# The first graph layer's dense planes, built in two passes instead of one

## The chip, the cores and the metric

The kernel runs on one core of a Trainium2 chip. The time is the device time of one execution in microseconds; three runs of the kernel before gave 6562.38, 6569.89 and 6572.55, median 6569.89.

## What is computed

A graph has 3125 nodes of 128 features and 100000 edges, sorted by destination. Four graph layers follow each other; the change touches only what the first prepares. The lines of the reference that matter:

```python
# layer 0: softmax over the edges that leave a node, then a weighted sum into the destinations
e = beta[0] * edge_weight
seg_max = jax.ops.segment_max(e, src, num_segments=n)
ex = jnp.exp(e - seg_max[src])
seg_sum = jax.ops.segment_sum(ex, src, num_segments=n)
p = ex / seg_sum[src]
h = jax.ops.segment_sum(norm_h[src] * p[:, None], dst, num_segments=n)
# layer 1 (attention) needs, for each pair of nodes, how many edges join them; layer 2 (GCN) their summed weight
```

The kernel turns the edge list into dense matrices of 3200 x 3200 numbers, three of them, called planes here: the summed weight (plane 0), the count with one added on the diagonal (plane 1), and the summed share `ex` (plane 2). The layers then multiply by strips of these planes.

## The kernel before

Nodes are cut into 25 tiles of 128. A **cell** is a pair of tiles (destination, source), 625 in all, destination first. Edges are sorted into cells, and each cell is filled up to whole **chunks** of 128 edges, at least one. There is room for `NCH` = 1408 chunks, 11 **blocks** of 128; those that no edge needs stand at the end and are blank.

- `cells` (L249) works out where each chunk goes and starts the sort: GpSimd scatters records (source, destination, weight) to DRAM, one indirect DMA (L307, then L517 in `sort_edges`) per pair of an edge chunk and a tile, 806 in all.
- `source_tops` (L530) runs beside the scatter. SyncE waits until the records of a block have landed, reads them (L577), `prep` on VectorE makes bit planes of them, they go through DRAM, and TensorE multiplies them by a code of the partitions (L706). Each product of 8 chunks tells which edges have which source, and VectorE reduces it to a maximum (L666). I call such a product a look. The two last, blank blocks come first (`ORDER`), the last two full ones wait for the whole scatter. Once the rest is in, `tops_of` reduces over tiles (L650, L651). TensorE turns the records upright, ScalarE copies them to `ends_col` and `w_col` (L683, L684).
- `edge_shares` (L719) makes `share_col`, one number per edge.
- `dense` (L793) runs over the 1408 chunks, 8 to a **turn**, 176 turns. VectorE builds the one-hot of the destinations and of the sources (L855, L856) and multiplies the first by weight and by share (L858, L859). TensorE multiplies the sources' one-hot with the three planes side by side, 384 columns (L898), adding into one of 8 PSUM banks, one per cell. When two cells are complete ScalarE copies them out (L834), puts zeros or the identity back (L843), and SyncE stores them (L813). The ring of one-hots has three turns: VectorE waits for the products of three turns before (L854). All three wait only on each other.
- `l0_sum` reads plane 2, `gat_layer` plane 1, `gcn_layer` plane 0.

Each engine runs its own list in order. Indirect DMAs are issued by GpSimd, whose descriptors it writes itself.

Of the kernel before, what the change touches and what calls it, by code (L numbers as in the profile page):

```python
# [248 lines left out]
def cells(nc, m):  # L249

    with phase(nc) as (sb, ps, sem, block_):
# [12 lines left out]
        end, end_i = sb("end", [NT, NT]), sb("end_i", [NT, NT], I32)  # L264
        spread_base = sb("spread_base", [NT, NT, NT])
# [45 lines left out]
        def _(sp):  # L311
# [25 lines left out]
            sp.wait_ge(ends_out, 16)  # L337
# [5 lines left out]
        def _(dve):  # L343
# [39 lines left out]
            step(v.tensor_tensor(base[:, :], base[:, :], psum[0:NT, 2, 0:1].to_broadcast([NT, NT]), ALU.add))  # L383
            step(v.tensor_tensor(end[:, :], base[:, :], chunks[:, :], ALU.add))
# [10 lines left out]
            step(v.tensor_scalar(cell[:, :], cell[:, :], -1.0, None, ALU.add))  # L395
# [74 lines left out]
        def _(pe):  # L470
# [10 lines left out]
            nc.tensor.matmul(psum[0:NT, 2, 0:1], later[0:NT, 0:NT], upto[:, NT - 1:NT], start=True, stop=True).then_inc(summed, 1)  # L481
# [40 lines left out]

def source_tops(nc, m):

    RANGES = [(0, (KB - 4) * P), ((KB - 4) * P, (KB - 2) * P), ((KB - 2) * P, NCH)]
    ORDER = [KB - 2, KB - 1, *range(KB - 2)]
    with phase(nc) as (sb, ps, sem, block_):
# [9 lines left out]
        seg, seg_row, of_tile = sb("seg", [P, 3, NT]), sb("seg_row", [NT, P]), sb("of_tile", [NT, NCH])  # L537
        all_rest, all_back = dump, tile_row
        last_tile, tile_all_i, tile_all = sb("last_tile", [KB, 1]), sb("tile_all_i", [KB, NPP], I32), sb("tile_all", [KB, NPP])
        below, until, until_i, until_row = sb("below", [KB, NPP]), sb("until", [KB, 1]), sb("until_i", [KB, 1], I32), sb("until_row", [1, KB], I32)  # L540
        used_i, used, first, blank = sb("used_i", [KB, 1], I32), sb("used", [KB, 1]), sb("first", [KB, 1]), sb("blank", [KB, 1])
        psum = ps("alike", [P, 3, 8, P])
        tp = ps("tp", [P, 2, 512])
        moved = [sem(f"moved{g}", True) for g in range(R)]
        landed, made, tables_in, until_ready, until_out, until_in, rows_in0, rows_in1, prepped, stored, coded, code_turned = (
            sem(n) for n in ("landed", "made", "tables_in", "until_ready", "until_out", "until_in", "rows_in0", "rows_in1", "prepped", "stored", "coded", "code_turned"))
        rows_in, part_in = [rows_in0, rows_in1], [sem("part_in0"), sem("part_in1")]
        tiles_in, turned, copied, laid, peaked, seg_ready, seg_turned, seg_laid, spread, d_ = (
            sem(n) for n in ("tiles_in", "turned", "copied", "laid", "peaked", "seg_ready", "seg_turned", "seg_laid", "spread", "d"))
        block = block_()  # L550
        per_part = PART // 8

        @block.gpsimd
        def _(pool):
# [1382 lines left out]
```

## Time and profile before

| | |
|---|---|
| median of three runs | 6569.89 us |
| span of the profiled execution | 6569.3 us |
| scatter, with the looks beside it | about 265 to 1320 us |
| shares | about 1320 to 1455 us |
| `dense`, first to last matmul | 1464.5 to 2430.4 us |
| TensorE busy over the span | 4443.9 us (68%) |
| VectorE busy | 3983.6 us (61%) |
| ScalarE busy | 1581.7 us (24%) |
| GpSimd busy | 1580.0 us (24%) |

### The profile page before, as it was taken

How to read it: one execution, taken by the hardware profiler on the slowest of the kernel's cores; microseconds unless marked ns; L12 is line 12 of the kernel's file. 1: busy time of each engine (PE TensorE's matmuls, PEld its weight loads, DVE VectorE, ACT ScalarE, POOL GpSimd, SP SyncE). 2: the span in 40 equal slices, each digit the busy share in tenths (PEclk: the TensorE clock that was granted, in tenths of full speed). 3: DMA queues.
4: the chain of work that ended last, by engine and by line, in shares of the span. 5: the costliest groups of instructions: out<-in, count | busy, mean ns of one | idle time of the engine just before them, and what ended most of it. 6: DMA issues, size and time to landing. Idle time of an engine off the chain costs nothing. (4 is left out here: it accounts for less than half of the span.)

```text
span 6569.3 us, 52785 instructions
## 1 busy us (share of the span) xinstructions
PE 4443.9 (68%) x15998; PEld 2526.9 (38%) x15998; DVE 3983.6 (61%) x4424; ACT 1581.7 (24%) x1860; POOL 1580.0 (24%) x1634
## 2 busy tenths in 40 slices
PE   3611202249998998998888799788878887444443
PEld 1100000035554554895333289333334443333333
DVE  6621213879887876888999999899980010111112
ACT  0100000002689301444555410345540003000000
POOL 1677777300000000000000000000000002777776
PEclk9999999999999999557999955899999998555555
DMA  3100101072578316453333366233326656222222
GB/s 59 20 14 11 17 10 19 18 283 69 150 205 238 89 59 213 143 163 104 113 113 113 98 199 177 83 109 113 113 91 257 250 225 182 52 53 53 53 53 57
DMA packets 624212, 729.36 MB, mean 111 GB/s; under 512 B 96362, under 2 KB 556424, under 8 KB 604726
## 3 DMA queue, kind: packets, MB, share of 16 engines
q1 hardware_dynamic: 571812, 669.98, 33.2%
q0 software_dynamic: 52144, 56.00, 3.7%
q8 instruction: 158, 2.59, 0.2%
q14 instruction: 98, 0.79, 0.0%
HBM read 542.42 MB, written 183.38 MB: 110 GB/s over the span
## 5 line engine op out<-in xcount | busy, mean ns | idle before, releaser
L1100 POOL DMA_INDIRECT ring<-rel_dram,rel_pair x806 | 766.3, 951 | 4560.1 <-POOLq L68 4314.9
L898 PE MATMUL total<-to,from 128*128 128x384 f32 x2816 | 938.0, 491 | 33.9 <-issue 28.2
L1703 PE MATMUL sums<-acc,hw 128*64 128x392 f32 x2144 | 741.7, 502 | 137.4 <-DVE acc L1637 137.0
L1180 PE MATMUL total<-ring,onehot 128*128 128x128 f32 x1612 | 415.5, 439 | 584.9 <-DMA ring<-rel_dram,rel_pair 584.3
L517 POOL DMA_INDIRECT cells_dram<-rec,place x742 | 730.6, 985 | 226.0 <-issue 218.4
L898 PEld LDWEIGHTS total<-to,from 128*128 128x128 f32 x2816 | 522.9, 190 | 449.3 <-issue 121.7
L1135 DVE TENSOR_SCALAR onehot<-iota,loc_pair 128x128 f32<-128x128 f32 x806 | 183.6, 291 | 811.9 <-PE total L1180 811.9
L706 PE MATMUL alike<-right,left 18*128 18x512 bf16 x352 | 174.2, 616 | 733.6 <-DVE top L666 630.7
L1180 PEld LDWEIGHTS total<-ring,onehot 128*128 128x128 f32 x1612 | 357.3, 324 | 643.0 <-issue 642.9
L1703 PEld LDWEIGHTS sums<-acc,hw 128*64 128x64 f32 x2144 | 268.4, 137 | 577.1 <-issue 304.0
L1703 PE MATMUL sums<-p,hw 128*64 128x392 f32 x1056 | 377.5, 500 | 62.7 <-DVE p L1637 62.5
L1561 ACT ACTIVATE acc<-acc,a_src 128x1568 f32<-128x1568 f32 x200 | 320.5, 1602 | 352.2 <-DVE acc L1598 352.2
L1561 ACT ACTIVATE h<-h,a_src 128x1568 f32<-128x1568 f32 x200 | 320.4, 1602 | 351.9 <-DVE h L1598 351.9
L1768 PE MATMUL total<-strip,xl 128*128 128x512 f32 (+1 forms) x1050 | 403.6, 547 | 1.6 <-ACT xl L1775 1.6
L1598 DVE SCALAR_TENSOR_TENSOR h<-steep,a_src,flat 128x1568 f32<-128x1568 f32 x200 | 367.7, 1838 | 40.8 <-ACT steep L1528 40.8
L1450 DVE CUSTOM_DVE_ANT_0 acc<-row,mask 128x3136 f32<-128x3136 f32 x100 | 342.2, 3422 | 68.6 <-ACT mask L1380 59.4
L1598 DVE SCALAR_TENSOR_TENSOR acc<-steep,a_src,flat 128x1568 f32<-128x1568 f32 x200 | 367.5, 1837 | 0.0
L706 PEld LDWEIGHTS alike<-right,left 18*128 18x128 bf16 x352 | 27.5, 110 | 874.7 <-DVE top L666 729.2
L636 DVE CAST lo_i<-rows 128x128 int32<-128x128 f32 x11 | 3.2, 294 | 589.6 <-DMA rows<-cells_dram 589.4
L834 ACT ACTIVATE stage<-total 128x768 f32<-128x768 f32 x313 | 251.0, 802 | 452.5 <-PE total L898 452.2
L1450 DVE CUSTOM_DVE_ANT_0 dump<-row,mask 128x3136 f32<-128x3136 f32 x100 | 342.1, 3421 | 4.8 <-ACT mask L1380 4.1
L855 DVE TENSOR_TENSOR to<-iota,acc 128x1024 f32<-128x1024 f32 x176 | 215.6, 1225 | 146.3 <-PE total L898 146.1
(346 smaller groups left out, 5991.4 us busy)
## 6 DMA issues: line engine op xcount, KB each, us to landing
strip<-ac_dram SPq DMA_DIRECT2D x100, 1600.0 KB, 6.5
count<-ac_dram SPq DMA_DIRECT2D x200, 784.0 KB, 4.2
ac_dram<-stage SPq DMA_DIRECT2D x625, 192.0 KB, 2.5
lo_row<-lo_dram SPq DMA_DIRECT2D x44, 1024.0 KB, 7.0
h<-ac_dram SPq DMA_DIRECT2D x26, 1600.0 KB, 8.3
acc<-ac_dram SPq DMA_DIRECT2D x24, 1600.0 KB, 8.2
rel_dram<-rows SPq DMA_DIRECT2D x25, 1024.0 KB, 5.4
mask_dram<-mask SPq DMA_DIRECT2D x25, 800.0 KB, 5.2
```

Of the source, the lines that this page charges most:

```text
L517: pool.indirect_dma_start(m.cells_dram[:, :], bass.IndirectOffsetOnAxis(ap=m.place[:, j:j + 1], axis=0), m.rec[:, j, :], None).then_inc(mo ...
L706: last = nc.tensor.matmul(out, left[:, :], right[q % 2][:, at0:at0 + 512], start=True, stop=True, skip_group_check=True)
L834: nc.scalar.activation(stage[:, i % STAGES, 0:n, :, :].rearrange("p c k d -> p c (k d)"), spots[:, spot:spot + n, 0:WIDTH], ACT.Copy).then ...
L855: v.tensor_tensor(to[:, b, :, 1, :], mid(m.iota[:, :], BB), bc(m.ends_col[:, 1, cols], P), ALU.is_equal).then_inc(marked, 1)
L898: nc.tensor.matmul(spots[:, at(spot), 0:WIDTH].rearrange("p o n -> p (o n)"), from_[:, n % RING, u, :], to[:, n % RING, u, :, :].rearrange ...
L1100: pool.indirect_dma_start(ring[:, j % SLOTS, :], None, m.rel_dram[:, :], bass.IndirectOffsetOnAxis(ap=m.rel_pair[:, j:j + 1], axis=0)).the ...
L1180: last = nc.tensor.matmul(total[:, at(col, D)], onehot[:, j % U, :], ring[:, j % SLOTS, :], start=False, stop=False, skip_group_check=True)
L1450: v.tensor_tensor_reduce(dump[i % 2][:, 0:2 * HALF], row[:, k, 0:2 * HALF], mask[T % MASKS][:, 0:2 * HALF], 1.0, -BIG, ALU.add, ALU.max, t ...
L1561: nc.scalar.activation(z[n % 4], z[n % 4], ACT.Exp, bias=a_src[:, 1, t, k:k + 1]).then_inc(exped, 1)
L1598: v.scalar_tensor_tensor(z[n % 4], steep[:, i % 2, kk, :], a_src[:, 0, t, k:k + 1], flat[:, i % 2, kk, :], ALU.add, ALU.max).then_inc(peak ...
L1703: last = nc.tensor.matmul(psum[kk * 2 * HC:(kk + 1) * 2 * HC, banks(i) + q, 0:PIECE], hw[:, t, k, :], p[n % 3][:, piece], start=t == 0, st ...
L1768: last = nc.tensor.matmul(total[:, cols], xl[:, t, :], into[:, cols], start=t == 0, stop=t == NT - 1)
```

## The change

The weight and the count plane are now built in `source_tops`, beside the scatter, and `dense` builds only the share plane.

- The blank chunks move to the front: `cells` counts the used chunks and adds the gap to every base, and the blocks are worked in order 0 to 10. Only the last block waits for the whole scatter. `tops_of(0)` covers blocks 0 to 9 and runs ahead of the last block's `prep`.
- In the first pass VectorE copies the upright records out of PSUM itself, and the one-hots read the record columns right in PSUM (`tp`), so that each of its three instructions a turn has one input in PSUM. The looks are now 4 chunks each, two per turn, between the matmuls of 256 columns. Four turns go ahead of a block's looks (`LAG`). PSUM holds two cells to a bank.
- ScalarE takes two cells out, puts the start values back, and issues the two stores itself.
- In `dense` VectorE makes the two one-hots, with `iota` and `ends_col` both in SBUF. GpSimd multiplies by the share. The matmuls have 128 columns.

```diff
@@ cells: vector
+            step(v.tensor_scalar(gap[:, :], psum[0:NT, 2, 1:2], -1.0, float(NCH), ALU.mult, ALU.add))
+            step(v.tensor_copy(gap_i[:, :], gap[:, :]))
+            step(v.tensor_scalar(base[:, :], base[:, :], gap[:, 0:1], None, ALU.add))
...
@@ source_tops
-    RANGES = [(0, (KB - 4) * P), ((KB - 4) * P, (KB - 2) * P), ((KB - 2) * P, NCH)]
-    ORDER = [KB - 2, KB - 1, *range(KB - 2)]
+    RANGES = [(0, (KB - 1) * P), ((KB - 1) * P, NCH)]
+    LAG = 4
...
+            def copy_columns(n):
+
+                cols = slice(n * P, (n + 1) * P)
+                dve.wait_ge(turned, n + 1)
+                v.tensor_copy(m.ends_col[:, :, cols], tp[:, 0:2, :]).then_inc(copied, 1)
+                v.tensor_copy(m.w_col[:, cols], tp[:, 2, :]).then_inc(copied, 1)
+
+            def mark(n):
+
+                b, cols = n % RING, slice(n % (P // BB) * BB, n % (P // BB) * BB + BB)
+                if n >= RING:
+                    dve.wait_ge(summed, (n - RING + 1) * BB)
+                v.tensor_tensor(to[:, b, :, 1, :], mid(m.iota[:, :], BB), bc(tp[:, 1, cols], P), ALU.is_equal).then_inc(marked, 1)
+                v.tensor_tensor(from_[:, b, :, :], mid(m.iota[:, :], BB), bc(tp[:, 0, cols], P), ALU.is_equal).then_inc(marked, 1)
+                dve.wait_ge(marked, 3 * n + 1)
+                v.tensor_tensor(to[:, b, :, 0, :], to[:, b, :, 1, :], bc(tp[:, 2, cols], P), ALU.mult).then_inc(marked, 1)
...
+            dve.wait_ge(tiles_in, 16)
+            for n in range(KB):
+                if n == KB - 1:
                     tops_of(0)
-                    tops_of(2)
...
+                prep(n)
+                copy_columns(n)
+                for k in range(LAG):
+                    mark(16 * n + k)
+                for k in range(P // 4):
+                    i, c0 = n * (P // 4) + k, n * P + k * 4
                     dve.wait_ge(laid, i + 1)
...
+                    v.tensor_reduce(top[:, c0:c0 + 4], alike[:, i % LOOKS, :, :], AX.X, ALU.max).then_inc(peaked, 1)
+                    if k % 2 == 1 and k // 2 + LAG < P // 8:
+                        mark(16 * n + k // 2 + LAG)
...
@@ source_tops: scalar
+            for i, cs in enumerate(HALVES):
+                n, spot, slot = len(cs), cs[0] % SPOTS, i % STAGES
...
+                    act.wait_ge(summed, end)
...
+                nc.scalar.activation(stage[:, slot, 0:n, :, :].rearrange("p c k d -> p (c k d)"), total[:, spot * FULL:(spot + n) * FULL],
+                                     ACT.Copy).then_inc(evicted, 1)
...
+                act.wait_ge(evicted, i + 1)
+                if q < NCELLS:
...
+                    nc.scalar.activation(total[:, spot * FULL:(spot + 2) * FULL], fresh[:, one:one + 2, :, :].rearrange("p c k d -> p (c k d)"),
+                                         ACT.Copy).then_inc(freed, 2)
+                for k, c in enumerate(cs):
+                    d, t = c // NT, c % NT
+                    act.dma_start(m.ac_dram[t][:, 0:2, d * P:(d + 1) * P], stage[:, slot, k, :, :]).then_inc(stored[slot], 16)
...
@@ source_tops: tensor
+                for k in range(LAG):
+                    sum_turn(16 * n + k)
+                for k in range(P // 4):
...
+                    nc.tensor.matmul(alike[:, i % LOOKS, :, :].rearrange("p u e -> p (u e)"), left[:, :], right[q % 2][:, at0:at0 + 512],
+                                     start=True, stop=True, skip_group_check=True).then_inc(laid, 1)
+                    if k % 2 == 1 and k // 2 + LAG < P // 8:
+                        sum_turn(16 * n + k // 2 + LAG)
...
@@ dense
+        @block.gpsimd
+        def _(pool):
+            for n in range(TURNS):
+                b, cols = n % RING, slice(n * BB, (n + 1) * BB)
+                pool.wait_ge(marked, 2 * n + 1)
+                nc.gpsimd.tensor_tensor(to[:, b, :, 1, :], to[:, b, :, 0, :], bc(m.share_col[:, cols], P), ALU.mult).then_inc(weighed, 1)
...
-                    sp.dma_start(m.ac_dram[t][:, :, d * P:(d + 1) * P], stage[:, i % STAGES, c % 2, :, :]).then_inc(stored[i % STAGES], 16)
+                    sp.dma_start(m.ac_dram[t][:, 2, d * P:(d + 1) * P], stage[:, i % STAGES, c % 2, :]).then_inc(stored[i % STAGES], 16)
...
-                v.tensor_tensor(to[:, b, :, 1, :], mid(m.iota[:, :], BB), bc(m.ends_col[:, 1, cols], P), ALU.is_equal).then_inc(marked, 1)
+                v.tensor_tensor(to[:, b, :, 0, :], mid(m.iota[:, :], BB), bc(m.ends_col[:, 1, cols], P), ALU.is_equal).then_inc(marked, 1)
                 v.tensor_tensor(from_[:, b, :, :], mid(m.iota[:, :], BB), bc(m.ends_col[:, 0, cols], P), ALU.is_equal).then_inc(marked, 1)
-                dve.wait_ge(marked, 4 * n + 1)
-                v.tensor_tensor(to[:, b, :, 0, :], to[:, b, :, 1, :], bc(m.w_col[:, cols], P), ALU.mult).then_inc(marked, 1)
-                v.tensor_tensor(to[:, b, :, 2, :], to[:, b, :, 1, :], bc(m.share_col[:, cols], P), ALU.mult).then_inc(marked, 1)
...
-                    pe.wait_ge(marked, 4 * (n + 1))
+                    pe.wait_ge(marked, 2 * (n + 1))
+                    pe.wait_ge(weighed, n + 1)
...
```

## Rows read from the trace of the kernel before

**Rows 1.** Stretch, length; PE, PEld, DVE, ACT, POOL busy (count); clock, DMA share, GB/s.

```profile
400.00:600.00 200.00, 33.45 (x70) 6.00 (x70) 44.75 (x55) 1.11 (x4) 151.87 (x158) 1.00 0.10 14
...
1100.00:1200.00 100.00, 17.75 (x37) 3.12 (x37) 75.79 (x125) 0.55 (x2) 79.28 (x69) 1.00 0.11 16
...
2000.00:2200.00 200.00, 178.91 (x491) 84.02 (x492) 140.46 (x123) 180.14 (x232) 0.00 (x0) 1.00 0.83 234
2200.00:2400.00 200.00, 200.00 (x622) 117.83 (x621) 179.34 (x156) 0.00 (x0) 0.00 (x0) 1.00 0.00 1
```

**Rows 2.** Groups of instructions, 400 to 600 us: count, busy us, mean ns.

```profile
L517 POOL DMA_INDIRECT cells_dram<-rec,place x158 | 152.5, 965 | 48.2 <-issue 46.6 <-DMA cells_dram<-rec,place 1.5
L666 DVE TENSOR_REDUCE top<-alike 128x8 f32<-128x1024 f32 x32 | 36.6, 1213 | 15.2 <-PE alike L706 14.9
```

**Rows 3.** SyncE's queue in order of time: start us, duration us, issue.

```profile
1110.35 0.35 SPq L577 DMA_DIRECT2D rows<-cells_dram  x1
...
1224.54 0.82 SPq L577 DMA_DIRECT2D rows<-cells_dram  x2
```

**Rows 4.** Groups of instructions of `dense`, and L898's minimum, median, maximum, first, last.

```profile
L898 PE MATMUL total<-to,from 128*128 128x384 f32 x2816 | 938.0, 491 | 33.9 <-issue 28.2 <-DVE to L859 5.5
...
L843 ACT ACTIVATE total<-fresh 128x768 f32<-128x768 f32 x309 | 251.8, 815 | 32.8 <-ACT stage L834 2.7
L834 ACT ACTIVATE stage<-total 128x768 f32<-128x768 f32 x312 | 250.5, 803 | 214.1 <-PE total L898 213.8
...
L898 PE MATMUL total<-to,from x2816: 486/486/1004, 1464.5 to 2430.4; 128*128 128x384 f32 x188
```

**Rows 5.** Order of time, VectorE in `dense`, one turn apart.

```profile
1477.55 1.22 DVE L855 TENSOR_TENSOR to<-iota,acc 128x1024 f32<-128x1024 f32 x1
...
1482.09 1.22 DVE L855 TENSOR_TENSOR to<-iota,acc 128x1024 f32<-128x1024 f32 x1
```

**Rows 6.** Order of time, VectorE and GpSimd in `cells`.

```profile
163.59 3.48 DVE L429 TENSOR_TENSOR h<-x,total 128x3200 f32<-128x3200 f32 x1
164.66 3.24 POOL L307 DMA_INDIRECT cells_dram<-rec,place  x1 [0.30 <-issue]
...
202.53 0.96 POOL L307 DMA_INDIRECT cells_dram<-rec,place  x1 [0.30 <-issue]
...
202.74 0.67 DVE L418 TENSOR_TENSOR prod<-rank,strip 128x500 f32<-128x500 f32 x1
```

**Rows 7.** Order of time, weight loads of the looks, two in a row.

```profile
1243.30 0.15 PEld L706 LDWEIGHTS alike<-right,left 18*128 18x128 bf16 x1 [0.28 <-issue]
1243.73 0.15 PEld L706 LDWEIGHTS alike<-right,left 18*128 18x128 bf16 x1 [0.28 <-issue]
```

**Rows 8.** Order of time, the first instruction of `prep` twice.

```profile
1228.41 0.25 DVE L636 CAST lo_i<-rows 128x128 int32<-128x128 f32 x1 [12.12 <-DMA rows<-cells_dram]
...
1235.33 0.24 DVE L636 CAST lo_i<-rows 128x128 int32<-128x128 f32 x1 [0.21 <-DVE back L1191]
```

**Rows 9.** Group of ScalarE copies out of PSUM, 128x512 and 128x256.

```profile
L683 ACT ACTIVATE acc<-tp 128x256 f32<-128x256 f32 x10 | 3.8, 384 | 972.7 <-PE tp L696 972.7
...
L1028 ACT ACTIVATE hT<-went 128x512 f32<-128x512 f32 x6 | 3.6, 598 | 4.4 <-PE went L1011 4.4
```

**Rows 10.** SyncE's issues of L813: minimum, median, maximum ns.

```profile
L813 SPq DMA_DIRECT2D ac_dram<-stage x625: 512/629/1915, 1476.1 to 2431.5; - x157
```

**Rows 11.** Groups of VectorE, 1100 to 1225 us, `tops_of`.

```profile
L651 DVE CUSTOM_DVE_ANT_0 dump<-top,other 128x896 f32<-128x896 f32 x25 | 27.3, 1093 | 0.9
...
L650 DVE TENSOR_SCALAR other<-tile_row 128x896 bf16<-128x896 f32 x25 | 15.7, 626 | 0.9
...
L651 DVE DVE_READ_ACCUMULATOR2_ANT seg<- 128x1 f32 x50 | 4.1, 82 | 0.0
```

**Rows 12.** Order of time, TensorE, products of one column.

```profile
2650.30 6.17 PE L1312 MATMUL sums<-ones,h 128*128 128x1 f32 x50
```

**Rows 13.** GpSimd's groups over the whole span.

```profile
L555 POOL IOTA shifts<- 128x1024 int32 x1 | 1.0, 1009 | 18.8 <-POOLq L68 18.8
```

More of the change, by code:

```diff
@@ L480, in _ @@
             pe.wait_ge(summed, 1)
-            nc.tensor.matmul(psum[0:NT, 2, 0:1], later[0:NT, 0:NT], upto[:, NT - 1:NT], start=True, stop=True).then_inc(summed, 1)
+            nc.tensor.matmul(psum[0:NT, 2, 0:1], later[0:NT, 0:NT], upto[:, NT - 1:NT], start=True, stop=True)
+            nc.tensor.matmul(psum[0:NT, 2, 1:2], ones[0:NT, 0:NT], upto[:, NT - 1:NT], start=True, stop=True).then_inc(summed, 1)
             pe.wait_ge(based, 2)
@@ L520, in sort_edges @@
     nc.gpsimd.sem_inc(landed, R)
+TURNS = NCH // BB
+RING = 3
+STAGES = 4
+HALVES = [range(c, min(c + 2, NCELLS)) for c in range(0, NCELLS, 2)]
+FULL = 2 * P
+LOOKS = 3
 def source_tops(nc, m):
-    RANGES = [(0, (KB - 4) * P), ((KB - 4) * P, (KB - 2) * P), ((KB - 2) * P, NCH)]
-    ORDER = [KB - 2, KB - 1, *range(KB - 2)]
+    RANGES = [(0, (KB - 1) * P), ((KB - 1) * P, NCH)]
+    LAG = 4
     with phase(nc) as (sb, ps, sem, block_):
@@ L536, in source_tops @@
         other = sb("other", [P, 2, NCH], BF16)
[L537 to L541, printed above, removed]
@@ L542, in source_tops @@
-        psum = ps("alike", [P, 3, 8, P])
-        tp = ps("tp", [P, 2, 512])
+        seg, seg_row, of_tile = sb("seg", [P, 2, NT]), sb("seg_row", [NT, P]), dump[0:NT, :]
+        all_rest, all_back = top, tile_row
+        last_tile, tile_all_i, tile_all = sb("last_tile", [KB, 1]), m.src_pair[0:KB, :], m.w_pair[0:KB, :]
+        below, until, until_i, until_row = dump[0:KB, 0:NPP], sb("until", [KB, 1]), sb("until_i", [KB, 1], I32), sb("until_row", [1, KB], I32)
+        gap_i, gap, first, blank = sb("gap_i", [KB, 1], I32), sb("gap", [KB, 1]), sb("first", [KB, 1]), sb("blank", [KB, 1])
@@ L686, in _, with word_of, need_of @@
+            for k in range(STAGES):
+                act.wait_ge(stored[k], 16 * sum(len(cs) for cs in HALVES[k::STAGES]))
         @block.tensor
         def _(pe):
+            def word_of(k):
+                return pe.value_load(m.spot_row[0:1, k:k + 1], min_val=SPOTS ** G, max_val=(NCELLS + 1) * SPOTS ** G - 1)
+            def need_of(word):
+                return pe.snap(word >> (3 * G), min_val=1, max_val=NCELLS)
+            pe.wait_ge(cleared, 2)
+            for b in range(4):
+                last = nc.tensor.matmul(total[:, b * 512:(b + 1) * 512], zeros_b[:, 0:P], zeros_b[:, :], start=True, stop=False, skip_group_check=True)
@@ L697, in _ @@
                 last.then_inc(turned, 1)
-                for q in range(n * PARTS, (n + 1) * PARTS):
-                    pe.wait_ge(part_in[q % 2], 16 * (q // 2 + 1))
-                    for i in range(q * per_part, (q + 1) * per_part):
-                        if i >= 3:
-                            pe.wait_ge(peaked, i - 2)
-                        for half in range(2):
-                            at0 = (i - q * per_part) * 8 * P + half * 512
-                            out = psum[:, i % 3, half * 4:half * 4 + 4, :].rearrange("p u e -> p (u e)")
-                            last = nc.tensor.matmul(out, left[:, :], right[q % 2][:, at0:at0 + 512], start=True, stop=True, skip_group_check=True)
-                        last.then_inc(laid, 1)
+                for k in range(LAG):
+                    sum_turn(16 * n + k)
```

203 lines of the change are left out of this document (111 added, 92 removed).

## Prediction

> **What bounds the kernel now.** I read the page's slices first, then the busy time by stretch, to see that three stages matter here: the scatter with the sort's look beside it (265 to 1320 us), the shares (1320 to 1455) and `dense` (1464 to 2431). In the scatter no compute engine is busy: of 200 us VectorE works 44.75, TensorE 33.45 and ScalarE 1.11, while GpSimd works 151.87 [rows 1]. The rest of GpSimd is issue: 158 indirect DMAs in 200 us are one per 1.27 us [rows 2]. So the scatter ends when GpSimd ends. The queue's issues of `rows` (L577) tell when a block of 128 chunks was ready: the last ones wait for the scatter until 1224.54, the one before them came at 1110.35 [rows 3]. In `dense` the matmul is the bound: 2816 records are 1408 chunks, busy for 938.0 of the 966 us from 1464.5 to 2430.4 [rows 4], thus 0.666 us a chunk with the halts, and 938.0/176 = 5.33 us a turn of eight chunks. VectorE needs 4.54 us a turn, which is the distance of two L855 rows with four one-hot instructions between them, 1.135 us each [rows 5]. ScalarE takes two cells at a time in 803 ns and 815 ns for putting back; from 2000 to 2200 it is 180 us busy with 116 such pairs, 232 cells, for some 245 chunks: there a cell is about one chunk. From 2200 to 2400 it does nothing: those are the blank chunks at the end [rows 1, 4].
>
> **Two resources that the change leans on.** First the port between VectorE and GpSimd. L429 subtracts with both inputs in SBUF and runs from 163.59 for 3.48 us; the indirect DMA that began at 164.66 takes 3.24 us instead of 0.96 and ends 0.83 us after it. L418 reads one input in PSUM, and the DMA beside it takes 0.96 [rows 6]. So GpSimd stands still through a VectorE instruction with two SBUF inputs, and not beside one with an input in PSUM. The Trainium skill's page on SBUF (State Buffer, "Who interferes with whom") says the same as a rule: such an instruction contends with a GpSimd instruction that reads SBUF, and the later one waits out the whole of the other. By that rule the one-hots of the first pass are harmless to the scatter and those of the second stand in the way of the multiplication; the trace agrees, with 3.24 against 0.96 us.
> Second, TensorE's clock. The column gives 1.00 in the scatter, but two weight loads of L706, one per 512 columns, lie 0.43 us apart [rows 7]: 512/1.2 = 427 ns, the lower level of 1.2 GHz. `dense` runs at the upper one.
>
> **Part 1, the first pass beside the scatter.** Per turn VectorE makes three one-hot instructions (3 x 1.135 = 3.41 us) and two reduces of 512. A reduce of 1024 is 1213 ns [rows 2], of which 1024/0.96 GHz would be 1.07; half of it is 0.61 at that pitch, two are 1.21. Together 4.62 us, 74 us for 16 turns. `prep` takes 6.9 us, from L636 at 1228.41 to the next at 1235.33 [rows 8], and the two copies and the first wait some 3. A block is 84 us of VectorE. TensorE needs 8 x 0.666 x 256/384 = 3.55 us and two looks of 0.21, 3.98 at the upper clock, and about twice that, 7.7, at the lower. It falls idle for each `prep`, so I add 5 us a block: 89.
> ScalarE is the new weight. A pair of cells is now 2 x 0.60 us (a 128x512 copy out of PSUM, 598 ns [rows 9]), and the two stores are issued by ScalarE itself. No row shows a store issued there. SyncE's issue of the three-plane store has a median of 629 and a least of 512 ns [rows 10]; I take 0.5 for two planes. Lying beside the putting back they make a pair 0.60 + 0.1 + 1.0 + 0.1 = 1.8 us; if they cost nothing 1.3; if nothing overlaps 2.3. Behind a store's issue wait the next pair's copy, the freeing of its spots, TensorE's matmuls, and through the ring VectorE's one-hots. In early blocks a cell has many chunks and this hides. In the last two, with a cell to a chunk, 64 pairs take 64 x 1.8 = 115 us (83 to 147) against 84 of VectorE.
> Now the times. Ten blocks from 290 us on, at 89 each, would end at 1180, so the early ones keep up: two blank blocks need no scatter, and their work of 180 us fills time in which VectorE idled. Block 8 ends at about 1100, block 9 becomes ready near 1110 [rows 3] and ends at 1110 + 10 + 115 = 1235. Then comes `tops_of(0)`, before in the wait for the scatter, now behind block 9. Its pair over 896 columns is 626 + 1093 ns and the read 82 [rows 11]; 384 more columns add 0.20 (two elements a cycle) and 0.40, so 2.40 us x 25 = 60 us, until 1295. Block 10: 10 + 115, until 1420; `tops_of(1)` over 128 columns 25 x 0.6 = 15; the rest as now 20. The shares begin at 1455 and not at 1320: **+135 us**. Bounds: ScalarE at 1.3 gives blocks of 89 and 1110 + 89 + 60 + 89 + 35 = 1383, +63; at 2.3 also block 8 grows by 40, and the end is near 1550, +230. The scatter itself is not delayed by the one-hots. It gains up to 12 us: in 1100 to 1200 only 69 DMAs went out where 79 do else [rows 1], because of `tops_of`. That is worth nothing, as block 10's work no longer begins at its end. The extra steps in `cells` (three short VectorE instructions, a matmul of one column, a 4-byte store) come to under 2 us on a path that waits for the scatter anyway.
>
> **Part 2, the shares.** Unchanged, 135 us, moved as they are.
>
> **Part 3, the second pass.** TensorE: matmuls are 128 columns, 0.666/3 = 0.22 us, but the weight load of two passes sets the pace: 50 records of L1312, with one column each, take 6.17 us [rows 12], 0.247 us per fp32 product; 8 are 1.97 us a turn, 4 at the lower clock. VectorE: two one-hots, 2.27. GpSimd: a multiplication of 128x1024 by a column; the trace has none. From below, its IOTA over 128x1024 takes 1.01 us [rows 13] and only writes; from above, two reads and a write one after the other are 3 x 1.01 = 3.03. Two reads in turn with the write beside them are 2.02, and with some start I take 2.3. (The Trainium skill's GPSIMD Engine Reference, section 3.1, has 4497 ns for 2048 elements, which as an estimate is 2.25 for half; the sum would be 9 us less.) ScalarE: 2 x 384 ns [rows 9] a pair, four pairs a turn at most, 3.1 us. SyncE: eight one-plane issues a turn, below 8 x 0.5 = 4 us.
> Both one-hots read `iota` and `ends_col`, both in SBUF, so by [rows 6] VectorE's 2.27 and GpSimd's 2.3 add up: 4.57, with 0.15 for the hand-overs 4.72. 176 turns are 831 us, and with start and end 840, against 966: **-126 us**. With 2.0 and no hand-over it is 752 + 9 (-205), with 3.03 and 0.3 it is 986 + 9 (+29).
>
> **Sum.** +135 - 126 = +9, on the span of 6569.3 us. That is 6578; the median of the runs, 6569.9, lies 0.6 above the span and is the same within its scatter. I put the time at **6575 us**. The gain that was there to take is the matmul time that moves beside the scatter (two thirds of 938 us, some 625); it is used up by the port in the second pass and the tail behind the scatter in the first. What is late next is VectorE and GpSimd together.
>
> **Rivals.**
> A. The forecast: the port adds both up, and the last two blocks go by ScalarE. Chance 0.60 in all, from 6450 to 6670; the sum lies so near zero that it splits 0.22 faster, 0.18 same, 0.20 slower.
> B. The port is no bound for a multiplication (only for descriptor writing, say): then a turn is the slowest of GpSimd 2.3, VectorE 2.27 and TensorE 1.97, and 3.3 in the late third; 176 x 2.45 + 55 = 486, -480 + 135: 6225 us. [Rows 6] speak against it, as the indirect DMA only reads its indices and is held all the same. 0.12.
> C. Slower: ScalarE's stores don't overlap with its copies, 2.3 us a pair. Place: blocks 8 to 10. It decides from 1.9 us a pair on, where part 1 costs more than 140. +230 - 126: 6675 us. For it speaks that the queue is in order; against it that 629 ns is with the DMA share at 0.8. 0.15.
> D. The multiplication takes 3 us or more: 6569 + 135 + 29 = 6735 us. Three streams in one port would do it. 0.08.
> E. The first pass costs little (ScalarE at 1.3, +63, and the hand-overs free): 6569 + 63 - 135 = 6500 us. 0.05.
>
> **Numbers.** Faster by over 0.2%: A 0.22 + B 0.12 + E 0.05 = 0.39. Within 0.2%, about what a measurement of this kernel can tell from no change: 0.18. Slower: 0.20 + 0.15 + 0.08 = 0.43. The range leaves out B and the ends of C and D: 6420 to 6730. The likeliest case alone is 6450 to 6670.
>
> **What would show it.** Right, if in the second pass a GpSimd multiplication and a VectorE one-hot never run in the same time and a turn is 4.6 to 4.9 us; if the reduces of the last two blocks wait for TensorE, and TensorE for ScalarE; if `tops_of(0)` starts after 1200; if the indirect DMAs stay at 0.96 us beside the one-hots. Wrong, if the multiplications overlap with one-hots (B), if ScalarE's copies come less than 1.4 us or over 2.1 us a pair apart (E, C), or if TensorE at the lower clock fills the late blocks, which would look like C with ScalarE idle.

## The result and the profile after

The kernel after takes 7315.9 us (median of four runs, 7306.9 to 7321.8) against 6571.2 us (6562.4 to 6573.3) for the kernel before on the same chip. The ratio is 1.1134, with a 95% interval of 1.1118 to 1.1149: slower by 745 us, where I had put +5 and a range up to +160. The milestones, read from the first and last records of each stage:

| us | before | after | change | predicted |
|---|---|---|---|---|
| last indirect DMA of the scatter ends | 1221.9 | 1200.9 | -21 | up to -12 |
| first matmul of the shares | 1325.4 | 2282.6 | +957 | +135 |
| shares' matmuls, first to last | 127 | 122 | -5 | 0 |
| matmuls of `dense`, first to last | 966.5 | 755.9 | -211 | -126 |
| span | 6569.3 | 7305.5 | +736 | +9 |

The page of the kernel after first: its head, the engines' busy time, then three of the costliest groups (count, busy us, mean ns, idle time before them and what ended it).

```profile
span 7305.5 us, 67515 instructions
...
PE 5004.2 (68%) x18817; PEld 3167.3 (43%) x18820; DVE 4221.3 (58%) x4727; ACT 1687.7 (23%) x2460; POOL 2055.4 (28%) x1810
...
L777 PE MATMUL total<-to,from 128*128 128x256 f32 x2816 | 979.7, 521 | 863.6 <-DVE to L677 846.0
...
L697 DVE TENSOR_REDUCE top<-alike 128x4 f32<-128x512 f32 x352 | 223.7, 685 | 997.9 <-PE alike L802 997.9
...
L984 PE MATMUL total<-to,from 128*128 128x128 f32 x2816 | 593.8, 346 | 167.0 <-issue 150.7
```

Two of these lines are the first pass. L777, the sums of weight and count, kept TensorE idle 863.6 us, and 846.0 of them ended with VectorE's one-hot (L677). L697, the reduce of a look, kept VectorE idle 997.9 us, all of them ended by TensorE's look (L802). TensorE waits for VectorE and VectorE for TensorE, each about as long as it works. That is the picture of two engines that take turns. The busy time by stretch says it again, in the columns of [rows 1]:

```profile
400.00:600.00 200.00, 114.77 (x339) 79.25 (x340) 92.87 (x110) 0.00 (x0) 152.13 (x158) 0.75 0.06 9
600.00:800.00 200.00, 108.72 (x326) 73.30 (x324) 101.58 (x133) 1.20 (x2) 151.82 (x159) 0.74 0.09 13
...
1800.00:2000.00 200.00, 113.11 (x326) 73.29 (x326) 92.99 (x113) 83.11 (x139) 0.00 (x0) 0.75 0.34 99
...
2600.00:2800.00 200.00, 158.75 (x750) 122.45 (x749) 113.20 (x94) 36.23 (x94) 131.84 (x47) 0.90 0.11 31
```

In each stretch of 200 us TensorE is busy 109 to 115 us and VectorE 93 to 102. Laid over each other in the trace, both work at once in only 15 to 18 us of each 200: they hardly ever overlap. It is the same at 400 us, beside the scatter, and at 1800, when GpSimd has long been done (0.00), and ScalarE is idle for all of the first stretch. So neither the scatter nor ScalarE sets this pace, which were my two candidates. A block takes 170.7 us, the first eight alike, where I had put 89: the reads of `rows` (L599), one per block, are as far apart as that in SyncE's queue, at the start of the scatter and behind its end:

```profile
386.49 0.35 SPq L599 DMA_DIRECT2D rows<-cells_dram  x1
...
557.16 0.35 SPq L599 DMA_DIRECT2D rows<-cells_dram  x1
...
1241.80 0.35 SPq L599 DMA_DIRECT2D rows<-cells_dram  x1
...
1412.44 0.35 SPq L599 DMA_DIRECT2D rows<-cells_dram  x1
```

One turn in the loop of a block, in order of time. After a look (L802), VectorE makes two reduces (L697) and three one-hots (L674, L675, L677); TensorE begins its 16 records of sums (L777) only then, and the next look stands behind them:

```profile
704.41 1.29 DVE L697 TENSOR_REDUCE top<-alike 128x4 f32<-128x512 f32 x2 [7.48 <-PE alike L802]
...
705.62 1.21 DVE L674 TENSOR_TENSOR to<-iota,tp 128x1024 f32<-128x1024 f32 x1
706.74 1.22 DVE L675 TENSOR_TENSOR from<-iota,tp 128x1024 f32<-128x1024 f32 x1
...
707.87 1.21 DVE L677 TENSOR_TENSOR to<-to,tp 128x1024 f32<-128x1024 f32 x1
...
709.53 5.76 PE L777 MATMUL total<-to,from 128*128 128x256 f32 x16 [4.94 <-DVE to L677]
...
715.22 0.60 PE L802 MATMUL alike<-right,left 18*128 18x512 bf16 x2
715.64 1.29 DVE L697 TENSOR_REDUCE top<-alike 128x4 f32<-128x512 f32 x2 [6.56 <-PE alike L802]
```

From one L697 to the next are 11.23 us: 4.67 of VectorE (704.41 to 709.08), 0.45 until the matmuls begin, 5.69 from there to the look behind them, and 0.42 from the look's start to the reduces. From 647.25 to 783.99 twelve such turns take 136.7 us, 11.4 each. The other 34.0 us of the 170.7 are the ends of the block: the last four turns of sums, `prep`, and the four turns that go ahead.

Why are they in lockstep, when four turns go ahead and the ring of one-hots has room for three? Both lists are written with the same lead. VectorE has, for turn j: two reduces, then `mark(j + 4)`. TensorE has: two looks, then `sum_turn(j + 4)`. The sum of turn j + 4 stands ahead of the looks of turn j + 1 and waits for `mark(j + 4)`. The reduces of turn j + 1 stand ahead of `mark(j + 5)` and wait for those looks. A block's first marks go ahead of its looks in the one list, but so do their sums in the other, and so the lead is spent before the loop begins. In the loop the ring is never more than one turn full.

Now the second pass. In order of time, near its start, GpSimd's multiplication (L902) and VectorE's one-hots (L948, L949):

```profile
2415.43 1.21 DVE L949 TENSOR_TENSOR from<-iota,acc 128x1024 f32<-128x1024 f32 x1
2415.59 2.81 POOL L902 TENSOR_TENSOR to<-to,acc 128x1024 f32<-128x1024 f32 x1 [1.16 <-DVE to L948]
...
2416.57 2.91 DVE L948 TENSOR_TENSOR to<-iota,acc 128x1024 f32<-128x1024 f32 x1
...
2419.40 1.21 DVE L949 TENSOR_TENSOR from<-iota,acc 128x1024 f32<-128x1024 f32 x1
2419.56 2.81 POOL L902 TENSOR_TENSOR to<-to,acc 128x1024 f32<-128x1024 f32 x1 [1.16 <-DVE to L948]
```

A turn is 3.97 us (2415.59 to 2419.56). The multiplication is listed with 2.81, but first stands behind L949 until that ends at 2416.64, and then takes 1.76, until 2418.40. L948 is listed with 2.91, stands until 2418.40, and ends 1.08 later. So VectorE and GpSimd shut each other out, 1.2 + 1.76 + 1.08 with 0.07 of overlap, as I had said; but this pace lasts only for the first thirteen turns. From then on a turn is 4.27 us. TensorE's clock does not make the difference: from 2480 to 2548 us it is granted in full (1.00), and sixteen turns in it take 4.27 us each. The waits from 2415 to 3171 us (who waited for whom: us in total, times, longest) name the engine:

```profile
DVE to L948 <- PE total L984: 314.2, 168, 2.7
...
PE total L984 <- issue: 150.7, 332, 0.8
...
PE total L984 <- POOL to L902: 4.8, 1, 4.8
```

```profile
L984 PE MATMUL total<-to,from x2816: 274/369/578, 2415.0 to 3170.6; 128*128 128x128 f32 x188
L984 PEldq ALU_OP  x2464: 36/36/36, 2414.8 to 3170.2; - x190
L984 PEldq FUSED_REGOPS  x1408: 46/46/46, 2414.9 to 3170.3; - x176
...
L962 PEldq TENSOR_LOAD <-spot_row x352: 295/301/433, 2406.6 to 3167.3; - x176
L962 PEldq FUSED_REGOPS  x352: 151/151/151, 2407.2 to 3167.7; - x176
```

The address of a product's PSUM bank comes from a table (`spot_row`). Each turn reads two words of it (2 x 0.30 us, with 2 x 0.15 behind them) and works out eight addresses (14 x 0.036 and 8 x 0.046), 1.78 us by the listed durations. An address step holds the queue for longer than it is listed with: from 2480 to 2548 us its start lies 0.08 to 0.10 us ahead of the queue's next one, 2.03 us a turn for the 22 of them. The kernel before has the same 2464 and 1408 steps under L898, but there the matmuls of 384 columns kept TensorE 5.33 us a turn [rows 4], and the steps lay under them.

### The profile page after: what moved, and what is told of

Same layout as the page of the kernel before. It is cut to its first block and busy times, and to the rows that moved or that the text cites. A ratio compares the mean times of both kernels' runs of the same rounds, so it can differ in the third digit from the quotient of the medians.

```text
span 7305.5 us, 67515 instructions
## 1 busy us (share of the span) xinstructions
PE 5004.2 (68%) x18817; PEld 3167.3 (43%) x18820; DVE 4221.3 (58%) x4727; ACT 1687.7 (23%) x2460; POOL 2055.4 (28%) x1810
## 5 line engine op out<-in xcount | busy, mean ns | idle before, releaser
L777 PE MATMUL total<-to,from 128*128 128x256 f32 x2816 | 979.7, 521 | 863.6 <-DVE to L677 846.0
L777 PEld LDWEIGHTS total<-to,from 128*128 128x128 f32 x2816 | 711.2, 266 | 1142.6 <-issue 1018.8
L902 POOL TENSOR_TENSOR to<-to,acc 128x1024 f32<-128x1024 f32 x176 | 494.5, 2810 | 1466.9 <-DVE to L948 1466.9
L697 DVE TENSOR_REDUCE top<-alike 128x4 f32<-128x512 f32 x352 | 223.7, 685 | 997.9 <-PE alike L802 997.9
L523 POOL DMA_INDIRECT cells_dram<-rec,place x742 | 713.3, 961 | 226.1 <-issue 214.8
L984 PE MATMUL total<-to,from 128*128 128x128 f32 x2816 | 593.8, 346 | 167.0 <-issue 150.7
L984 PEld LDWEIGHTS total<-to,from 128*128 128x128 f32 x2816 | 459.1, 214 | 302.3 <-issue 271.1
L728 ACT ACTIVATE stage<-total 128x512 f32<-128x512 f32 x313 | 186.7, 596 | 1608.9 <-PE total L777 1585.2
L948 DVE TENSOR_TENSOR to<-iota,acc 128x1024 f32<-128x1024 f32 x176 | 236.7, 1345 | 318.0 <-PE total L984 314.2
```

The lines of the kernel that those rows point to most:

```text
L523: pool.indirect_dma_start(m.cells_dram[:, :], bass.IndirectOffsetOnAxis(ap=m.place[:, j:j + 1], axis=0), m.rec[:, j, :], None).then_inc(mo ...
L777: nc.tensor.matmul(total[:, at(spot, FULL)], from_[:, n % RING, u, :], to[:, n % RING, u, :, :].rearrange("p k d -> p (k d)"), start=False ...
L902: nc.gpsimd.tensor_tensor(to[:, b, :, 1, :], to[:, b, :, 0, :], bc(m.share_col[:, cols], P), ALU.mult).then_inc(weighed, 1)
L948: v.tensor_tensor(to[:, b, :, 0, :], mid(m.iota[:, :], BB), bc(m.ends_col[:, 1, cols], P), ALU.is_equal).then_inc(marked, 1)
L984: nc.tensor.matmul(spots[:, at(spot), 0:P].rearrange("p o n -> p (o n)"), from_[:, n % RING, u, :], to[:, n % RING, u, 1, :], start=False, ...
```

## The experiments

My theory before the first run was the lockstep for the first pass, and for the second the port at the start and TensorE's queue elsewhere, 0.3 us a turn above it. The rivals: ScalarE's pair (the forecast's own term) and TensorE's low clock for the first pass, the port alone for the second.

**1. One lead made smaller.** TensorE's sums of a turn go two ahead instead of four, VectorE's one-hots stay four ahead. No work is changed, and the clock should rise by itself if it was an effect.

```diff
-    LAG = 4
+    LAG, LAG_PE = 4, 2
...
-                for k in range(LAG):
+                for k in range(LAG_PE):
                     sum_turn(16 * n + k)
...
-                    if k % 2 == 1 and k // 2 + LAG < P // 8:
-                        sum_turn(16 * n + k // 2 + LAG)
+                    if k % 2 == 1 and k // 2 + LAG_PE < P // 8:
+                        sum_turn(16 * n + k // 2 + LAG_PE)
```

> The changed kernel with TensorE's list two turns behind VectorE's in the first pass (TensorE adds turn j+2 where VectorE marks turn j+4), nothing else. Lockstep theory: in the changed kernel both lists run the looks and the same turn j+4 in the same order, so that one engine always waits for the other, 10.7 us a turn (VectorE 4.8, TensorE 5.8). With the offset a turn is the longer of the two, 4.8 to 5.2 us, a block 88 us, the shares begin near 1430 instead of 2282, the time is 6420 to 6520. Rival, ScalarE with its stores is the bound, or TensorE's lower clock alone: the turn stays over 9 us and the time above 7100.

Measured: 6495.8 us, ratio 0.9903 to the kernel before (0.9886 to 0.9919). The change of one number took away 820 us. Order of time, in a block beside the scatter:

```profile
734.14 1.22 DVE L677 TENSOR_TENSOR to<-to,tp 128x1024 f32<-128x1024 f32 x1
...
734.16 3.73 PE L777 MATMUL total<-to,from 128*128 128x256 f32 x16
...
735.28 1.28 DVE L697 TENSOR_REDUCE top<-alike 128x4 f32<-128x512 f32 x2
...
739.87 1.28 DVE L697 TENSOR_REDUCE top<-alike 128x4 f32<-128x512 f32 x2
```

A turn is 4.59 us instead of 11.4, VectorE's own work, and the matmuls (3.73 us now) begin beside its one-hots. A block is 85.3 us, the stretch from 600 to 800 us has

```profile
600.00:800.00 200.00, 160.27 (x641) 110.05 (x640) 186.03 (x235) 61.66 (x103) 152.16 (x157) 0.90 0.35 86
```

160 us of TensorE and 186 of VectorE, and the granted clock is 0.90 instead of 0.74 with nothing done for it. The shares begin at 1466.6. The lockstep is the cause of +816 of the +957 us. The clock rose with no work taken away, so it is a consequence of the order and not the cause. Without the lockstep the first pass costs +141.

**2. ScalarE twice as long, on the kernel after.** Every pair of cells is copied out two times, one after the other.

```diff
                 nc.scalar.activation(stage[:, slot, 0:n, :, :]..., total[:, spot * FULL:(spot + n) * FULL],
                                      ACT.Copy).then_inc(evicted, 1)
+                act.wait_ge(evicted, i + 1)
+                nc.scalar.activation(stage[:, slot, 0:n, :, :]..., total[:, spot * FULL:(spot + n) * FULL],
+                                     ACT.Copy).then_inc(twice, 1)
+                act.wait_ge(twice, i + 1)
```

> The changed kernel, in the first pass ScalarE copies each pair of cells out twice, one after the other: 0.7 us more a pair, 313 pairs. Lockstep theory: four pairs a turn are 4 x 2.4 = 9.6 us, below a turn of 10.7, so under 60 us more, and only in the last blocks. Rival, ScalarE is the bound: 313 x 0.7, 215 us more.

Measured, one execution: 7375.9 us, 60 more, at the edge of what I had put. 313 pairs were made about 1.2 us longer each (2.86 us instead of 1.70, experiment 8); a first pass bound by ScalarE would have grown by over 300 us. The shares begin 66 us later, and 59 of these come in the last three blocks, where a cell is about one chunk. So ScalarE does not bound the kernel after, and comes near to it only at the end.

**3. One one-hot instruction less in the first pass.** The multiplication by the weight is left out, so plane 0, and with it layer 2, lacks the weights.

```diff
+            step(v.memset(to[:, :, :, 0, :], 0.0))
...
-                v.tensor_tensor(from_[:, b, :, :], ...).then_inc(marked, 1)
-                dve.wait_ge(marked, 3 * n + 1)
-                v.tensor_tensor(to[:, b, :, 0, :], to[:, b, :, 1, :], bc(tp[:, 2, cols], P), ALU.mult).then_inc(marked, 1)
+                v.tensor_tensor(from_[:, b, :, :], ...).then_inc(marked, 2)
```

> The changed kernel without the weight multiplication of the first pass (the weight plane stays zero, so the output lacks layer 2's weights): VectorE has two instructions a turn instead of three. The trace shows VectorE idle for 998 us, so by idle time this should give nothing. Lockstep theory: each piece of the cycle counts in full, 176 x 1.14 = 200 us less in the first pass. Rival, TensorE or ScalarE bound: within 30 us of the changed kernel.

Measured, one execution: 7158.2 us, 158 less where I had put 200, and the shares begin at 2121.3 instead of 2282.6. VectorE is busy only half of the first pass, and still less work of it shortens the pass. A block falls from 170.7 to 157.3 us. I had reckoned with 16 turns a block; only 12 stand in the loop. From 617.01 to 740.98 those take 10.33 us each, against 11.4: 1.07 of the 1.14 us that one instruction takes. In a chain of two engines each one's work counts in full, and this is what the lockstep asks for. Had TensorE or ScalarE bounded the pass alone, less work of VectorE would have changed little.

**4. The second pass without the port.** `iota` is copied once into PSUM, so each one-hot has one input there; the spots move together, two to a bank, to make room. The first pass stays in lockstep.

```diff
-        total = ps("total", [P, 8 * 512])
+        total, iota_p = ps("total", [P, 4 * 512]), ps("iota_p", [P, P])
...
+            v.tensor_copy(iota_p[:, :], m.iota[:, :]).then_inc(cleared, 1)
...
-                v.tensor_tensor(to[:, b, :, 0, :], mid(m.iota[:, :], BB), ...
+                v.tensor_tensor(to[:, b, :, 0, :], mid(iota_p[:, :], BB), ...
```

> The changed kernel, in the second pass the one-hots read the numbers 0 to 127 from PSUM (a copy made once), so that they have one input in SBUF; the cells are packed two to a bank to free one. Port theory: GpSimd's multiplication falls from 2.81 to about 1.8 us, its length without the wait, L948 from up to 2.92 to 1.21, and they run at the same time. The first third, blank chunks at 3.97 us a turn, falls to TensorE's pace. If that pace is 4.2 us with register work per chunk, the pass gains only what lies above it, 20 to 60 us. Rival, the port is the only bound of the pass: 2.3 us a turn, 350 us less.

Measured: 7308.9 us, 7 less than the kernel after (ratio to before 1.1144 [1.1125, 1.1162] and 1.1134 [1.1118, 1.1149], the same), and `dense` 756.7 against 755.9 us, where I had put 20 to 60 us less. I had taken the 3.97 us to last for the blank third of the pass, and it lasts thirteen turns. The multiplication alone did get shorter, 1895 ns instead of 2810:

```profile
L902 POOL TENSOR_TENSOR to<-to,acc x176: 1894/1895/1897, 2410.6 to 3158.2; 128x1024 f32<-128x1024 f32 x176
```

So the port had been there and had cost nothing: without it a turn is 4.27 us all the same. That TensorE's queue holds it there is what the next two runs test. This is where the rival B of the prediction falls. Its mechanism (no port) was made true here, and its gain didn't come.

**5 and 6. The second pass without the address work, and with the port put back.** Both have the leads of experiment 1. The bank of a product is now fixed by its place in the turn, so no address is worked out, and ScalarE copies from a spare bank: the share plane stays empty, all else is done as often as before. The two words a turn are still read, as the wait for a free place needs them. Experiment 5 has `iota` in PSUM, experiment 6 in SBUF.

```diff
-                    spot = pe.snap((word >> (3 * c)) & (SPOTS - 1), min_val=0, max_val=SPOTS - 1)
...
-                                     spots[:, at(spot), 0:P]...
+                                     spots[:, u, 0:P],
```

> The kernel of the offset and of the numbers in PSUM together, and in the second pass TensorE writes each chunk to a place known when the program is built instead of one worked out in registers; ScalarE copies from a bank beside it, so the share plane is empty and the output is not the reference's. Register theory: 4.27 us a turn are TensorE's own queue, two register steps and an address for each chunk and a load for each four. Without the address work a turn falls below 3.5 us and the second pass from 757 to under 620. Rival, a loop through the ring of three or ScalarE holds the pass: it stays over 730.

> As the run with fixed places, but the one-hots read the numbers from SBUF again, so VectorE and GpSimd meet at the port (share plane empty here too). Port theory: a turn is 1.14 + 1.07 + 1.77 = 3.97 us, as in the blank third of the changed kernel, and the pass 700 us, while its partner without the meeting goes below. Rival, the port costs nothing beyond the order of the instructions: both runs take the same.

Measured, one execution each: 6249.8 and 6456.0 us; `dense` takes 507.5 and 719.3 us. Without the port a turn is 2.26 us over the first 110 turns or so, and VectorE is busy without a break there (200.00 of 200 us from 1640 to 1840); with the port it is 3.97 over the first 145. In the last 30 turns, where a chunk is nearly a cell, both come to 4.4 to 4.6, on which nothing here was tried. The two multiplications, TensorE's matmuls, and the reading of the words:

```profile
L902 POOL TENSOR_TENSOR to<-to,acc x176: 1896/1897/1900, 1598.7 to 2096.2; 128x1024 f32<-128x1024 f32 x176
...
L988 PE MATMUL total<-to,from x2816: 274/275/577, 1600.9 to 2108.0; 128*128 128x128 f32 x188
...
L966 PEldq TENSOR_LOAD <-spot_row x352: 294/302/440, 1594.9 to 2103.8; - x176
```

```profile
L902 POOL TENSOR_TENSOR to<-to,acc x176: 2805/2812/2815, 1597.7 to 2307.9; 128x1024 f32<-128x1024 f32 x176
...
L986 PE MATMUL total<-to,from x2816: 274/275/577, 1600.8 to 2319.7; 128*128 128x128 f32 x188
```

The address work is worth 757 - 507 = 250 us once the port is gone (experiment 7 against 5), and it is the address steps alone, since the 352 readings of a word are all there at 2.26 us a turn. They come to 2.03 us a turn by their starts, and the turn fell by 2.01, down to VectorE's pace. The edit also spreads the products over eight places where a cell's went to one, and no run has that alone; but at the full clock the kernel after begins each product's weight load 0.1 us behind that product's last address step, so it is the steps that TensorE waits for. Further, the port is worth 212 us once the address work is gone; taken away alone, the port is worth nothing (experiment 4), and the address work some 37 us (756 to 719). Two bounds lie 0.3 us a turn apart, 3.97 and 4.27, and only both together would pay. Below them, at 2.26, stand VectorE's two one-hots at 1.13 each.

**7. Both edits, 1 and 4.**

> Offset in the first pass and the numbers in PSUM in the second. Register theory: as the second pass is held by TensorE's queue, the numbers in PSUM add nothing to the offset: within 10 us of it, 6490. Port theory: 20 us or more below it.

Measured: 6487.3 us, ratio 0.9892 (0.9875 to 0.9908), not to be told from experiment 1 (0.9886 to 0.9919). `dense` takes 757.4 us. The port is worth nothing here either, as the address work is still there.

**8. ScalarE twice as long again, without the lockstep.** The edit of experiment 2 on the kernel of experiment 7.

> Offset and numbers in PSUM, and in the first pass ScalarE copies each pair out twice, 0.7 us a pair. With the lockstep gone ScalarE's time counts where a cell is about one chunk: blocks 9 and 10 of 64 pairs and part of block 8, 70 to 130 us more than without. If ScalarE did not hold the last blocks, under 30 us.

Measured, one execution: 6733.5 us, 246 more, with the shares at 1692.9 instead of 1464.7. I expected 70 to 130, which was too little. A pair of ScalarE's, in order of time:

```profile
1502.75 0.60 ACT L728 ACTIVATE stage<-total 128x512 f32<-128x512 f32 x1 [0.41 <-issue]
...
1503.37 0.60 ACT L731 ACTIVATE stage<-total 128x512 f32<-128x512 f32 x1
...
1504.60 0.60 ACT L741 ACTIVATE total<-fresh 128x512 f32<-128x512 f32 x1 [0.63 <-ACT stage L731]
1504.62 0.89 ACTq L745 DMA_DIRECT2D ac_dram<-stage  x2
1505.61 0.60 ACT L728 ACTIVATE stage<-total 128x512 f32<-128x512 f32 x1 [0.41 <-issue]
```

A pair takes 2.86 us instead of 1.70, since the second copy waits for the end of the first (0.63 us ahead of L741 too): 1.16 us more, not the 0.7 I had reckoned with. 64 pairs in each of blocks 9 and 10 would make 128 x 1.16 = 148 us, and in the trace these two take 134 us longer, of the 228 by which the shares start later. The other 94 come from blocks 5 to 8, which now last 101 to 174 us and push block 9. So in the last blocks ScalarE's pair is the bound, as the forecast had it, and it is so only when the lockstep is gone: the same edit cost 60 us in experiment 2.

**9. The other lead.** `LAG_PE = 3` instead of 2, else experiment 7.

```diff
-    LAG, LAG_PE = 4, 2
+    LAG, LAG_PE = 4, 3
```

> Offset and numbers in PSUM, but TensorE only one turn behind VectorE in its list (adds j+3 where VectorE marks j+4). Lockstep theory: one turn is enough to break the loop, since the products of turn j+3 no longer wait for one-hots made at the same place: a block under 95 us and the time within 60 us of 6487. If TensorE needs the second turn to cover the way of the semaphores, a block lies between 95 and 150.

Measured, one execution: 6540.7 us, 53 more than experiment 7; a block is 94.4 us instead of 85.3, and the shares begin at 1508.8. Both are inside what I had put. In order of time:

```profile
680.82 1.28 DVE L697 TENSOR_REDUCE top<-alike 128x4 f32<-128x512 f32 x2
...
681.34 0.69 PE L777 MATMUL total<-to,from 128*128 128x256 f32 x2 [0.76 <-DVE to L677]
...
685.87 0.60 PE L802 MATMUL alike<-right,left 18*128 18x512 bf16 x2
...
686.29 1.29 DVE L697 TENSOR_REDUCE top<-alike 128x4 f32<-128x512 f32 x2 [0.80 <-PE alike L802]
...
691.05 1.29 DVE L697 TENSOR_REDUCE top<-alike 128x4 f32<-128x512 f32 x2
```

VectorE still waits for a look in nine of twelve turns, 0.2 to 0.8 us, and a turn is 5.09 us on average (12 turns from 676.23 to 737.25). The two lists read it as the same cycle with two turns going round in it: VectorE's 4.67 and 0.45, TensorE's 4.53 (681.34 to 685.87) and 0.42 make 10.1 us for two. With two turns between the leads three go round, an estimated 3.4 us each by the same sum. That is less than VectorE's own 4.59, which is the pace of experiment 1.

**10. The tail filled.** On experiment 7: `tops_of(0)` covers blocks 0 to 8 only, and is no longer one run of 60 us between blocks 9 and 10. One tile of it goes between the turns of the last two blocks, where VectorE waits for ScalarE's pairs.

```diff
-    RANGES = [(0, (KB - 1) * P), ((KB - 1) * P, NCH)]
+    RANGES = [(0, (KB - 2) * P), ((KB - 2) * P, NCH)]
...
-                if n == KB - 1:
-                    tops_of(0)
...
+                    if n >= KB - 2 and k % 2 == 0 and k < 26:
+                        tops_of(0, range((n - KB + 2) * 13 + k // 2, min((n - KB + 2) * 13 + k // 2 + 1, NT)))
```

> Offset and numbers in PSUM, and the maxima over tiles of blocks 0 to 8 are taken one tile at a time inside blocks 9 and 10, where VectorE waits for ScalarE, and no longer in one piece of 60 us between them. ScalarE theory: VectorE has 25 to 40 us of halt in each of these blocks, so of the 60 us some 35 to 55 go: 6435 to 6455. Rival, the halts are not there: the 54 us only move and the time stays within 10 us of 6487.

Measured: 6439.6 us, ratio 0.9817 (0.9803 to 0.9830): 48 us less than experiment 7, inside what I had put, with the shares at 1411.8 instead of 1464.7, and the fastest of all that keep the result. This beats the kernel before by 1.8%. In its busy time by stretch, 1200 to 1400 us has VectorE at 161 of 200 (experiment 7: 148):

```profile
1200.00:1400.00 200.00, 117.58 (x389) 66.83 (x388) 160.66 (x252) 99.92 (x168) 9.27 (x9) 0.85 0.42 121
```

Not tried: one store for a pair of cells in the first pass, and a cheaper way to the addresses in `dense` that keeps the plane, by which experiment 5 says up to 250 us were to be had with the numbers in PSUM.

## Why the prediction was wrong

**The step that failed** is in part 1: "Together 4.62 us, 74 us for 16 turns ... A block is 84 us of VectorE ... I add 5 us a block: 89." Both engines' work in it was sized well. In experiment 1 VectorE's turn is 4.59 us and a block 85.3; TensorE's sums take 3.73 us at the clock they then get, against 3.55 put. What failed was to take a turn as the longer of the two. The order of the two lists makes it their sum, with the hand-overs: 4.67 + 0.45 + 5.3 to 6.8 + 0.4, thus 11.4 us a turn in the loop and 170.7 a block. I named the lead ("four turns go ahead of a block's looks") in the change, and never laid the two lists beside each other; the diff alone shows it, without any trace. Ten blocks at 170.7 instead of 85.3 or so outlast the scatter by far, and from there each costs its whole length. The bounds of +63 to +230 varied only ScalarE's pair, and so none of them could hold +957.

**TensorE's clock** was weighed ("3.98 at the upper clock" and "7.7" at the lower), and the 5 us a block for it were far too little for this kernel. The granted clock of the first pass is 0.74 to 0.75: the matmuls run at the lower level for part of a turn and at the upper for the rest (in the turn shown, after a halt of 4.94 us, 0.50 until 713.5 us and 1.00 from there), and their turns of 5.3 to 6.8 us lie between 3.73 and twice that. But experiment 1 got 0.90 with the same work, so the clock is a consequence. It adds an estimated 1.5 to 3 us to each turn of the lockstep, by these lengths.

**ScalarE's pair** was put at 1.8 us and takes 1.70, from one L728 to the next, where the two stores' issue (0.89 us for both) begins with the putting back and outlasts it by 0.3 us:

```profile
1901.13 0.60 ACT L728 ACTIVATE stage<-total 128x512 f32<-128x512 f32 x1 [0.42 <-PE total L777]
1901.82 0.60 ACT L737 ACTIVATE total<-fresh 128x512 f32<-128x512 f32 x1
1901.83 0.89 ACTq L741 DMA_DIRECT2D ac_dram<-stage  x2
...
1902.82 0.60 ACT L728 ACTIVATE stage<-total 128x512 f32<-128x512 f32 x1 [0.41 <-issue]
```

It holds no block of the kernel after (experiment 2) but does hold blocks 9 and 10 when the lockstep is gone (experiments 8 and 10), and `tops_of(0)` took its 60 us between them. With the lockstep away, experiment 1 starts the shares 141 us late, and I had put 135. The part's other milestones came as put once the lockstep was gone: in experiment 1 block 9 begins at 1108 us, `tops_of(0)` ends at 1297 and the last reduce of block 10 is at 1425, against 1110, 1295 and 1420. In the kernel after the lockstep covered them.

**The scatter** was not delayed by the one-hots in PSUM. The indirect DMAs keep their 0.96 us beside them (L523: 954, 958 and 1965 ns least, median and most), and they end 21 us sooner, at which nothing begins. In the kernel after even this had lost its use.

**The second pass** was put at 4.72 us a turn and took 4.27. The port is there, but it set only the first thirteen turns. GpSimd's multiplication was sized at 2.3 us, and takes 1.76 once it has the port and 1.895 in experiment 4; with 2.21 of VectorE it makes the 3.97 us, without the 0.15 for hand-overs. (By the Trainium skill's GPSIMD Engine Reference, section 3.1, the estimate had been 2.25; the measurement decides.) The lockout itself is 2.81 against 1.895 us for the multiplication and 3.97 against 2.26 us for the turn, by nothing but where `iota` lies; the trace agrees with the rule of the Trainium skill's SBUF (State Buffer), "Who interferes with whom". What I missed is TensorE. This is the second step that failed: the term "8 are 1.97 us a turn" left out the address work of its queue, about 2.0 us a turn, which had lain under matmuls of 384 columns (5.33 us a turn by [rows 4]). Experiments 4 to 6 showed in its place 4.27 us a turn with the addresses and at most 2.26 without. The cover was taken away by the change itself, and I never priced the work under it. The two errors went opposite ways, 0.75 us too much at the port and 2.3 us too little in TensorE, and what the turn came to was the larger of the two pieces' true sizes, 4.27. So -126 came out as -211 us. That the sign was right is luck: the gain forecast rested on the port, and the port did not set the time.

**Rivals.** A's pieces are there, but not its sum. B needs more than a free port: without the port the turn is still 4.27 us. C and D, the slow ends of ScalarE and GpSimd, did not come: 1.70 and 1.76 us. Nor did E's mechanism, whose sum was also off: with hand-overs free part 3 comes to -153 and not -135. None of the slower rivals names what happened; a rival in which two in-order engines wait for each other in a cycle was missing.

## What to carry to other kernels

When two engines feed each other in both directions, write their lists side by side and follow one turn round the cycle: if both run the same lead, the lead is spent before the loop begins, and a turn is the sum of the engines and not the longer one. A difference of d turns between the leads lets d + 1 turns share the cycle; here 0, 1 and 2 gave 11.4, 5.09 and 4.59 us a turn, the last being VectorE's own work. And where a change makes the bounding work shorter, price what had lain under it, the queue's own address work included.

## What the runs showed of the hardware

- TensorE's queue took 2.0 us more for eight fp32 products of 128 columns when their PSUM addresses came from a table in SBUF: 4.27 us a turn, against at most 2.26 without; the 22 steps that work out addresses, listed with 36 and 46 ns, held the queue for 2.03 us a turn by their starts. The clock is not the reason, as a turn was 4.27 us at a granted clock of 1.00 too. Reading two words a turn from SBUF (0.30 us each) was done in both.
- The issue of two stores on ScalarE's queue (median 0.39 us each, two in 0.89) ran beside ScalarE's own activation of 0.60 us, outlasted it by 0.3 us, and the next activation began 0.1 us behind the issue's end.
- GpSimd's multiplication of 128x1024 fp32 by a broadcast column took 1.895 us alone, less than two of its writes of that size [rows 13].
- A VectorE instruction that stands at the port is listed with its wait in it (2.91 us for 1.21), and so is GpSimd's (2.81 for 1.76 to 1.9): the busy times of both are too large by what they wait.
